# Folded queries in four parts, key products behind them, a later second norm and fewer means in the drain of a decoder layer

## The edit

The two folds of 16 matmul instructions each become four folds of half the size, after steps 36 to 39 (`B + 4` to `B + 7`). The copy to `w_eff` moves from the end of step 36 to the end of step 39. The products of the first pair of own batches, one channel after each of steps 37 to 40, become two after step 40 and two after step 41. The second norm's last operation on VectorE, for batches from X2_LATE = 25 on, moves from the end of a step to the next step, behind the maximum of the cross scores. The negated means on GpSimd (`nmu1`, `nmu2`) are left out for batches whose norm doesn't read them (from 28 and 25 on).

```diff
@@ gpsimd
-                    nc.gpsimd.tensor_scalar(nmu1[:, :], mv1[:, 0:1], -1.0, 0.0, ALU.mult, ALU.add).then_inc(s1["nmu1_ok"], 1)
+                    if b < X1_LATE:
+                        nc.gpsimd.tensor_scalar(nmu1[:, :], mv1[:, 0:1], -1.0, 0.0, ALU.mult, ALU.add).then_inc(s1["nmu1_ok"], 1)
...
-                    nc.gpsimd.tensor_scalar(nmu2[:, :], mv2[:, 0:1], -1.0, 0.0, ALU.mult, ALU.add).then_inc(s1["nmu2_ok"], 1)
+                    if b < X2_LATE:
+                        nc.gpsimd.tensor_scalar(nmu2[:, :], mv2[:, 0:1], -1.0, 0.0, ALU.mult, ALU.add).then_inc(s1["nmu2_ok"], 1)
@@ scalar
             def folded_keys():
-                act.wait_ge(s2["weff_ps"], 2)
+                act.wait_ge(s2["weff_ps"], 4)
                 copy(w_eff[:, :], bank[4][:, :]).then_inc(s2["weff_ok"], 1)
...
-                if i == B + 4:
+                if i == B + 7:
                     folded_keys()
@@ vector, slot 0, behind the maximum of the cross scores
+                    b = i - 12
+                    if c == 0 and live(b) and b >= X2_LATE:
+                        dve.wait_ge(s1["rstd2_ok"], b + 1)
+                        nc.vector.tensor_scalar(x2_of(b), y2[:, :], mv2[:, 0:1], rstd2[:, :], ALU.subtract,
+                                                ALU.mult).then_inc(s1["x2_late"], 1)
...
-                    b = i - 11
-                    if c == 7 and live(b) and b >= X2_LATE:
-                        dve.wait_ge(s1["rstd2_ok"], b + 1)
-                        nc.vector.tensor_scalar(x2_of(b), y2[:, :], mv2[:, 0:1], rstd2[:, :], ALU.subtract,
-                                                ALU.mult).then_inc(s1["x2_late"], 1)
@@ tensor
-            def fold_keys(q):
-
-                if q == 0:
+            def fold_keys(q, part):
+
+                if q == 0 and part == 0:
                     pe.wait_ge(s1["s_max"], SLOTS * B)
                     pe.wait_ge(wq_in, 16 * 2 * PH)
-                for h in range(PH):
+                for h in range(PH // 2 * part, PH // 2 * part + PH // 2):
...
-            FOLD_AT = {B + 2: [0], B + 3: [1]}
-            OWN_AT = {B + 5: [(0, 0)], B + 6: [(0, 1)], B + 7: [(0, 2)], B + 8: [(0, 3)], B + 11: [(1, 0), (1, 1)]}
+            FOLD_AT = {B + 4: (0, 0), B + 5: (0, 1), B + 6: (1, 0), B + 7: (1, 1)}
+            OWN_AT = {B + 8: [(0, 0), (0, 1)], B + 9: [(0, 2), (0, 3)], B + 11: [(1, 0), (1, 1)]}
...
-                for q in FOLD_AT.get(i, ()):
-                    fold_keys(q)
+                if i in FOLD_AT:
+                    fold_keys(*FOLD_AT[i])
```

## The program it belongs to

```python
# x (32, 128, 128), ctx (32, 120, 128)
x = _layernorm(x + attn(x, ...), axis=-1)      # differential attention, 16 heads x 2 maps, then w_proj
x = _layernorm(x + softmax(x @ ctx.T) @ ctx, axis=-1)      # cross attention
x = _layernorm(x + ffn(x, ...), axis=-1)

def ffn(inputs, gamma, beta, w_q, keys, key_in, key_out):   # product keys, 8 heads, 32 keys a side
    x = inputs.reshape(b * n, d)
    mu = jnp.mean(x, axis=0)                   # statistics over every row of all 32 batches
    var = jnp.mean(jnp.square(x - mu), axis=0)
    xn = (x - mu) * jax.lax.rsqrt(var + 1e-5) * gamma + beta
    q = (xn @ w_q.T).reshape(b, n, 2, h, kd).transpose(2, 0, 1, 3, 4)
    sim = jnp.einsum('pbnhd,hkpd->pbnhk', q, keys)
    # top 8 of each side, of their sums the top 8: idx, scores
    o = jnp.einsum('bnd,bnhkd->bnhk', inputs, key_in[idx])
    o = gelu(o) * softmax(scores)
    return jnp.einsum('bnhk,bnhkd->bnd', o, key_out[idx])
```

## Where the time went without the edit

| | |
|---|---|
| median of 3 runs | 397.12 us (396.35 to 397.37) |
| the profiled execution | 396.53 us, span 394.4 us on core 7 |
| the eight cores' spans | 390.1 to 394.4 us |
| busy share of the span | PE 82%, DVE 85%, ACT 68%, POOL 52% |
| the chain that ended last, by engine | PE 30%, POOL 24%, DVE 17%, issue 13%, ACT 11% |

### Profiler output for the unedited kernel

One profiled execution on the slowest core, in us unless ns is written; L12 is line 12 of the kernel. 1 busy time (PEld: TensorE's weight loads), 2 busy tenths in 40 slices (PEclk: granted clock), 3 DMA queues, 4 the chain that ended last, 5 costly groups with the idle time before them and its releaser, 6 DMA issues.

```text
span 394.4 us, 13165 instructions; the slowest of 8 cores (390.1 to 394.4 us)
## 1 busy us (share of the span) xinstructions
PE 324.0 (82%) x4687; PEld 200.9 (51%) x4687; DVE 336.4 (85%) x1123; ACT 266.4 (68%) x761; POOL 206.4 (52%) x593
## 2 busy tenths in 40 slices
PE   8699999999999999999999999999968560034574
PEld 3444555555555555555555555557646430033574
DVE  5168798999999999999999999997356589999895
ACT  3334799899998999899989999888652451003320
POOL 1111154667678768777777867867555310280221
PEclk9699999999999999999999999999988895555658
DMA  2974775468568776654456445510000300000001
GB/s 66 188 135 105 102 120 108 101 105 132 102 100 111 124 111 91 123 123 111 88 117 130 105 95 97 95 33 5 3 2 0 106 1 1 0 4 5 0 3 29
DMA packets 91816, 30.36 MB, mean 77 GB/s; under 512 B 76008, under 2 KB 91368, under 8 KB 91624
## 3 DMA queue, kind: packets, MB, share of 16 engines
q1 hardware_dynamic: 91608, 29.45, 41.0%
q10 hardware_dynamic: 144, 0.07, 0.1%
HBM read 11.94 MB, written 0.26 MB: 31 GB/s over the span
## 4 chain that ended last, share of the span: by engine, by line
PE 30%; POOL 24%; DVE 17%; issue 13%; ACT 11%; DMA 2%; SPq 1%; POOLq 1%; DVEq 0%; ACTq 0%
PE psum L1162 6%; PE psum L1212 6%; ACT p L613 5%; ACT qk_parts L559 3%; PE psum L1085 3%; POOL rstd L500 3%; DVE topi L933 3%; PE psum L1243 3%; POOL rstd L476 2%; DMA bias_t<-in_L_attn_b_proj 2%; PE psum L1218 2%; DVE nmax L806 2%; PE psum L1274 2%; DVE top L924 2%; POOL qk_parts L482 2%
## 5 line engine op out<-in xcount | busy, mean ns | idle before, releaser
L806 DVE TENSOR_REDUCE nmax<-psum 128x4 f32<-128x512 f32 x256 | 171.7, 676 | 13.4 <-PE psum L1212 12.1
L613 ACT ACTIVATE p<-psum 128x512 f32<-128x512 f32 x256 | 148.3, 614 | 20.5 <-PE psum L1218 18.6
L1212 PE MATMUL psum<-k,q 32*128 32x128 bf16 x1024 | 89.0, 215 | 3.7 <-ACT p L613 1.6
L1218 PE MATMUL psum<-q,k 32*128 32x128 bf16 x1024 | 90.3, 216 | 0.6 <-ACT p L613 0.5
L1212 PEld LDWEIGHTS psum<-k,q 32*128 32x128 bf16 x1024 | 55.4, 92 | 63.0 <-DVE nmax L806 43.1
L1162 PE MATMUL psum<-p,vp 128*32 128x256 f32 x1024 | 68.7, 385 | 0.2 <-ACT p L613 0.2
L1218 PEld LDWEIGHTS psum<-q,k 32*128 32x128 bf16 x1024 | 56.1, 92 | 3.4 <-ACT p L613 2.0
L482 POOL TENSOR_TENSOR qk_parts<-qk_rest,qk_parts 128x128 bf16<-128x128 f32 x32 | 14.6, 456 | 64.7 <-ACT qk_parts L559 64.4
L559 ACT ACTIVATE qk_parts<-psum 128x384 bf16<-128x384 f32 x64 | 27.9, 489 | 19.7 <-PE psum L1243 16.9
L1162 PEld LDWEIGHTS psum<-p,vp 128*32 128x32 f32 x1024 | 26.6, 109 | 18.2 <-ACT p L613 0.7
L1243 PE MATMUL psum<-w_qkv,xT_all 128*128 128x384 f32 x64 | 27.5, 512 | 0.0
(11 more groups left out here) (179 smaller groups left out, 726.2 us busy)
## 6 DMA issues: line engine op xcount, KB each, us to landing
xT_all<-in_xT SPq DMA_DIRECT2D x8, 256.0 KB, 3.7
x_all<-in_x SPq DMA_DIRECT2D x8, 256.0 KB, 3.2
cT_all<-in_ctxT SPq DMA_DIRECT2D x8, 240.0 KB, 3.4
c_all<-in_ctx SPq DMA_DIRECT2D x8, 240.0 KB, 3.8
wq_s<-in_L_ffn_w_q SPq DMA_DIRECT2D x16, 64.0 KB, 2.2
iota_t<-const_iota SPq DMA_DIRECT2D x1, 1024.0 KB, 5.9
gel<-in_L_ffn_key_in SPq DMA_DIRECT2D x4, 128.0 KB, 7.4
k<-qk_parts SPq DMA_TRANSPOSE x32, 3.3
```

Of the source, the lines that this page charges most:

```text
L613: nc.scalar.activation(p32[:, k, :], st_bank[k % 2][:, :], ACT.Exp, scale=SCALE).then_inc(s1["exp_ok"], 1)
L806: nc.vector.tensor_reduce(nmax[b % 2][:, MC * k:MC * k + MC], s_bank[k % 2][:, :].rearrange("q (g k) -> q g k", g=MC), AX.X, ALU.max, nega ...
L1212: last_s = mm(s_bank[at % 2][:, cols], q4[scored % DEEP][rows, slot, :], k4[scored % DEEP][rows, slot, :], start=True, stop=True)
L1218: last_st = mm(st_bank[k % 2][:, cols], k4[b % DEEP][rows, slot, :], q4[b % DEEP][rows, slot, :], start=True, stop=True)
```

## Forecast, written ahead of the run

It took TensorE to set the pace in steps 34 and 35, and summed 3.2 + 0.4 - 0.6 - 0.7 = 2.3 us of gain, rounded down to 2.1, giving 395.0 us, 8 times in 10 between 393.2 and 397.0.

## Measured

New time over old: 1.0042, so close to no change.

The changed kernel takes 398.86 us (median of 20 runs) and the kernel before 397.1 us (20 runs); the ratio is 1.0042 with a 95% interval of 1.0027 to 1.0058. Medians here are over all executions; ratios and their intervals leave out those few in which cores of one die ran several per cent longer at a lower granted clock. The forecast was 395.0 us, with a range of 393.2 to 397.0. The profiled execution of the changed kernel took 398.84 us, with core spans of 392.1 to 396.6 us.

What follows compares the result with a forecast made beforehand.

Steps and rivals of the forecast that it cites:

- Folds out of steps 34 and 35 give 3.2 us: Steps 34 and 35: without folds, later scores and exponentials start earlier; 3.2 us gained of 3.6 us ScalarE idle time.
- The four parts take the place of one channel of products: no difference: After steps 37 to 39: fold parts of about 0.9 us each replace a 1.04 us channel, with no difference.
- The late norm and the left-out means give 0.4 us: Cross scores' maximum freed of a 0.35 us operation; 0.19 us GpSimd means mostly beside the path; together 0.4 us gained.
- The copy costs 0.6 us and the pairs of channels 0.7: Step 40: copy delays the exponential some 0.6 us; after steps 40 and 41, products delay value product and transposes about 0.7.
- The clock as a matter of chance: Uncertain part: more TensorE work after step 36 may keep the clock up, bringing 1 to 2 us, or the fall moves.
- The way to a slower kernel that the prediction named: Products and transposes of steps 40 to 42 at half speed: some 3 us more, about 398.4 us; slower by over 0.3%: 0.08.
- 3.2 - 0.6 - 0.7 = 1.9 of the forecast: Forecast terms: folds' gain 3.2 us, less the copy's delay of 0.6 and the late products' 0.7.

## Looking back

### Why the prediction was wrong

The forecast was 395.0 us and the kernel takes 398.86. The main cause of the outcome is TensorE's granted clock. In the changed kernel TensorE stands at the lower level (1.2 GHz) for 17.2 us between step 36 and the statistics over all rows (median core), against 9.5 us before, and the work that was moved there runs at half speed. Nine matmuls over zeros ("idle matmuls") put into steps 37 to 39, with nothing else changed, cut that to 3.3 us and the time from 398.86 to 394.78 us.

- **Folds out of steps 34 and 35 give 3.2 us: right.** From the end of step 34 to the end of step 36 the median core took 15.84 us and takes 12.42, 3.4 us less, and every core shows it.
- **"The four parts take the place of one channel of products: no difference": this is the step that failed.** It set a part's duration of 0.9 us against the channel's 1.04 us and left out what the swap does to the clock. By duration the two are indeed alike at either level: 0.98 and 1.04 us at full clock, 1.77 and 1.93 at half clock. But with the folds put back where they were and only the products late, the lower level still lasted 17.1 us and the kernel took 399.68 us; with the products in their old place as well it was 7.0 us and 397.19 us. The products' late place alone cost 2.5 us. A channel is 4 matmul instructions of 256 columns, a part 8 of 32; whether that is why the one kept the clock and the other didn't was not tested. And at half clock the parts and the copy hold up the chain: steps 38 to 40 take 5.14, 4.28 and 4.82 us where without them (products late as well) they took 4.34, 3.35 and 3.09. That is 3.5 us, as much as the folds had gained; the two kernels' times, 398.86 and 399.68 us, have overlapping intervals.
- **The late norm and the left-out means give 0.4 us, as the means are mostly beside the path: wrong on the path, and the size is open.** The chain that ended last in the kernel before passes through such a mean on GpSimd, about 0.2 us, in every step from 36 on. Put alone into the kernel before, the two small parts made step 40 0.56 us and the stretch behind it 0.43 us shorter, and the whole stretch from the end of step 34 to the statistics 1.7 us, part of it by the clock. The time fell by 0.37 us, not clear of its interval.
- **The copy costs 0.6 us and the pairs of channels 0.7: at full clock the first is low and the second right.** With the clock held up by idle matmuls, step 40 took 2.55 us in the kernel without copy and parts at this place and 3.54 us with them, 1.0 us: the copy also waits for the last part, which ends 0.5 us after the maximum. The products' late place made the stretch to the statistics 7.38 us instead of 6.67, 0.7 us. At the clock they got, step 40 and this stretch are 4.82 and 9.08 us, another 1.28 and 1.70.
- **The clock as a matter of chance: wrong.** The prediction read 0.58 in the window from 295 to 300 us and hoped that the part after step 36 would keep the clock up. It did put off the fall, from 2.7 to 4.6 us after the end of step 36 in the median core, and step 37 became 0.97 us shorter. But nothing behind it brought the clock back before the pair of channels after step 40, on any of the eight cores. The way to a slower kernel that the prediction named was this pair and its neighbours at half speed, for 3 us and 398.4 us in all; it gave 8 in 100 to a kernel slower by over 0.3%. The 3 us are there, 1.28 and 1.70. But the half clock already lay over steps 38 and 39, which cost another 0.9 and 1.4 us against the kernel with idle matmuls, and this it didn't name. That 398.4 is so near to 398.86 us is in part luck, and 3 us on top of 395.0 are 398.0.

With the clock held up the loss is gone, but no gain is left in the time either. The kernel before with the late norm, the left-out means and the same nine idle matmuls took 395.04 us, ratio 0.9930 (0.9903 to 0.9956) to the kernel before; the changed kernel with them took 394.78 us, ratio 0.9937 (0.9919 to 0.9956). Without idle matmuls the two took 397.19 and 398.86 us. So the clock accounts for about 1.9 us, give or take 1.7 by the intervals: the whole loss, by these medians. In the trace of the changed kernel with idle matmuls the three cores that stayed at full clock took 34.7 us from the end of step 34 to the statistics, where the kernel before with small parts and idle matmuls took 36.5 in the median core: 1.8 us less, close to the 3.2 - 0.6 - 0.7 = 1.9 of the forecast. On four other cores the pair fell to half clock and they took 36.3 to 36.6 us.

The account in the trace: from the end of step 34 to the statistics the median core took 39.39 us before and 40.09 after, +0.7 us of the 1.8 us measured. The time is that of the slowest core. Between the slowest cores of the two profiles the spans differ by 2.2 us: 0.2 up to the end of step 34, 1.2 in that stretch (38.8 and 40.0 us), and 0.8 behind it (80.6 and 81.4 us), where the cores of the changed kernel spread from 79.9 to 81.9 us and those before from 80.4 to 80.9. What makes this last part isn't shown. The moment at which the cores end step 34 varies from 270.7 to 277.5 us over the profiles of all these kernels, with no part of the change ahead of it, so a single profile per kernel can't settle it. Also open is why, with one channel of products put back after each of steps 37 to 40 beside the parts of the folds, the clock came back early on four cores and late on four (spans of 388.3 to 391.0 against 393.5 to 397.3 us, and 401.69 us in all).

### What to carry to other kernels

Where TensorE is at the edge of its clock, two pieces of its work can't be swapped by their durations alone: read the granted clock of the windows on either side, on every core, as the slowest core sets the time and the cores of one execution differ. Work in a sparse stretch may be what holds the clock for the chain around it. A test costs a few lines: idle matmuls in the gaps, into a free bank; if the granted clock of these windows rises and the time falls although work was added, it was the clock. Add them to the kernel before as well, or a gain of the clock passes for a gain of the change.

### What the runs showed of the hardware

- Matmuls over zeros count for the clock: with three of 512 columns a step for three steps, the lower level shrank from 17.2 to 3.3 us in the median core, and the time from 398.86 to 394.78 us. The Trainium skill, "TensorE: Matmul & The Clock Gate", section "What's actually happening", says that the throttled state is the default and activity releases it; these runs agree, 17.2 against 3.3 us at the lower level.
- A fuller row of TensorE isn't a faster one. With one channel of products put back after each of steps 37 to 40 beside the parts of the folds, core 1 was busy 3.91 of 4 us between 294 and 298 us at a granted clock of 0.50 and stayed there to 310 us, while core 3 of the changed kernel with idle matmuls was busy 2.90 of 4 us at 1.00.
- One program in one execution spreads by it: in that same kernel with the products put back, 4.7 us at the lower level on core 7 and 27.3 us on core 1, spans of 388.3 and 394.7 us.
